# Self attention moved into the block and strand of cross attention and expert choice, with mixer or spectrum beside all three

### Which function is being tuned?

```python
x = _layernorm(x + _L0_attn_ref(x, ...))     # "mixer": a state-space scan with 4 heads
x = _layernorm(x + _L0_xattn_ref(x, ctx))    # "cross attention", 16 heads of width 8, 154 context tokens
x = _layernorm(x + _L0_ffn_ref(x, ...))      # "expert choice": 2 of 8 experts per sequence
x = _layernorm(x + _L1_attn_ref(x, ...))     # "self attention"
x = _layernorm(x + _L1_xattn_ref(x, ...))    # "text": sparse cross attention, FFT convolution, FFN
x = _layernorm(x + _L1_ffn_ref(x, ...))      # "mixture": 2 hops of a mixture of 6 experts

def _L1_attn_ref(x, ...):                    # 16 heads of width 8
    Q = (x @ Wq.T + bq) ...; K = (x @ Wk.T + bk) ...; V = (x @ Wv.T + bv) ...
    scores = jnp.einsum('bhqd,bhkd->bhqk', Q, K) / jnp.sqrt(jnp.float32(hd))
    scores = scores + jax.nn.sigmoid(et_gate) * tp + is_gate    # tp: a bias by distance
    attn = jax.nn.softmax(scores, axis=-1)
    return jnp.matmul(attn, V) ... @ Wo.T + bo
```

### Which lines change?

Self attention becomes a stage, `attn_stage`, joined behind cross attention and expert choice in strand 1, in one block with the mixer or the spectrum as strand 0. Its tiles take the memory of cross attention's tiles, with some shared: six score buffers `p` instead of eight, ten unit buffers `pt`, and values summed by groups of four units instead of eight. The stacked operands come in two halves (`stack_halves`, which cross attention had already) instead of four quarters. In the last pass its scores use three PSUM banks instead of four, and the spectrum uses bank 7 alone: its transform is done in two halves. Weights of the second half are loaded in two parts, one beside the last pass and one beside the first text stage, with an empty block that waits for the second. The orders in `TURNS` are new.

```diff
-def attn1(nc, K, ps, X, s, tag, b, contexts, parts_dram, middle, fetch_next):
...
+NP, NPT = 6, 10
+def attn_tiles(nc, stack, tag):
...
+    for name, shape in (("vp", [P, T, HG, P]), ("mn", [P, NUNIT]), ("p", [P, NP, S]), ("pt", [P, NPT, T, P]),
+                        ("rs", [P, T, NH])):
+        tiles[name] = sb(name, shape)
...
+def attn_stage(K, ps, C, X, s, before, banks_free, sides, contexts, middle, parts_dram, b, fetch_next):
...
+    TURN, VALUES = sides, sides + 3
...
+    def tensor(eng):
+        def scores(n):
...
+            if n >= sides:
+                eng.wait_ge(s["mn"], n - sides + 1)
+            eng.matmul(ps[:, n % sides, :], qs[:, HG * j + g, t * P:(t + 1) * P], ks[:, HG * j + g, :], start=True,
+                       stop=True).then_inc(s["sc"], 1)
+        def turn(n):
+            if n == 0 and banks_free:
+                eng.wait_ge(*banks_free)
+            eng.wait_ge(s["p"], n + 1)
...
+        def values(u, k):
...
+                mm = eng.matmul(ps[32 * g:32 * g + 32, VALUES, t * P:(t + 1) * P],
+                                vp[:, k, j, 32 * g:32 * g + 32], pt[:, (4 * u + g) % NPT, k, :],
...
+        yield
+        eng.wait_ge(*before)
+        eng.matmul(ps[:, 0, :], K["a1_wq"][:, :], X[:, :], start=True, stop=True).then_inc(s["proj"], 1)
+        eng.matmul(ps[:, 1, :], K["a1_wk"][:, :], X[:, :], start=True, stop=True).then_inc(s["proj"], 1)
+        yield
...
+        for n in range(sides):
+            yield
+            scores(n)
+        for n in range(NUNIT):
+            if n + sides < NUNIT:
+                yield
+                scores(n + sides)
+            yield
+            turn(n)
+            if n >= 6 and n % 4 >= 2:
+                for k in (0, 1) if n % 4 == 2 else (2, 3):
+                    yield
+                    values(n // 4 - 1, k)
...
+    def sync(eng):
...
+        stack_halves(eng, s, parts, (qs, ks), parts_dram)
...
 def spectrum_stage(...)
-    KS, F0, F1 = 4, 5, 6
+    BANK, NB = 7, NF // P // T
...
-        for f in range(NF // P):
-            for k in range(T):
-                mm = eng.matmul(ps[:, F0 + f // T, (f % T) * P:(f % T + 1) * P],
-                                K["fwd"][:, k, f * P:(f + 1) * P], ks[:, k, :], start=(k == 0), stop=(k == T - 1))
-        mm.then_inc(s["kf"], 1)
+        for half in range(NB):
+            if half:
+                yield
+                eng.wait_ge(s["kfc"], half)
+            for f in range(half * T, (half + 1) * T):
+                for k in range(T):
+                    mm = eng.matmul(ps[:, BANK, (f % T) * P:(f % T + 1) * P], K["fwd"][:, k, f * P:(f + 1) * P],
+                                    ks[:, k, :], start=(k == 0), stop=(k == T - 1))
+            mm.then_inc(s["kf"], 1)
...
 TURNS = {
     "mixer": {
-        "tensor": ((1,1), (0,5), (1,4), (0,3), (1,4), (0,1), (1,19), (0,1), (1,5), (0,2), (1,1), (0,2), (1,3),
-            (0,2), (1,17), (0,1), (1,4), (0,1), (1,20), (0,2), (1,1), (0,2), (1,1), (0,2), (1,1), (0,2), (1,1),
-            (0,3), (1,1), (0,3), (1,1), (0,2), (1,1), (0,2), (1,1), (0,1), (1,10), (0,1), (1,8), (0,1), (1,1)),
+        "tensor": ((0,1), (1,1), (0,10), (1,1), (0,1), (1,2), (0,1), (1,1), (0,1), (1,4), (0,1), (1,3), (0,1),
+            (1,37), (0,1), (1,1), (0,1), (1,3), (0,1), (1,2), (0,1), (1,1), (0,1), (1,1), (0,1), (1,2), (0,2),
+            (1,1), (0,1), (1,1), (0,1), (1,3), (0,1), (1,1), (0,1), (1,2), (0,1), (1,8), (0,1), (1,4), (0,1), (1,1),
+            (0,1), (1,3), (0,2), (1,1), (0,3), (1,1), (0,1), (1,7), (0,1), (1,209)),
...
     "spectrum": {
-        "tensor": ((0,1), (1,78), (0,1), (1,1), (0,1), (1,4), (0,1), (1,1), (0,1), (1,19), (0,1), (1,2)),
+        "tensor": ((1,4), (0,1), (1,75), (0,1), (1,5), (0,1), (1,20), (0,1), (1,3), (0,1), (1,1), (0,1), (1,193),
+            (0,1)),
-        "vector": ((0,2), (1,6), (0,5), (1,43), (0,15), (1,3), (0,1), (1,1), (0,1), (1,2), (0,2), (1,14), (0,1),
-            (1,2), (0,1), (1,2)),
+        "vector": ((0,1), (1,3), (0,1), (1,1), (0,3), (1,2), (0,1), (1,43), (0,11), (1,1), (0,2), (1,15), (0,1),
+            (1,2), (0,2), (1,2), (0,2), (1,2), (0,2), (1,10), (0,1), (1,19), (0,1), (1,85), (0,1)),
...
+        def crossed(own, tag, b, banks_free, sides, fetch_next):
+            with ExitStack() as before:
+                crossing = cross_tiles(nc, before, "c0" + tag)
+                chosen = choice_tiles(nc, before, "ec0" + tag, crossing)
+            tiles = attn_tiles(nc, own, "a1" + tag)
...
+            return in_turn(in_turn(one, two), three), one["read"]
...
         with nc.Fori(0, B - 1) as b:
             with ExitStack() as scope:
                 tiles = mixer_tiles(nc, scope, "mix")
-                crossing = cross_tiles(nc, scope, "c0")
-                cross = cross_of(crossing, choice_tiles(nc, scope, "ec0", crossing))
-                run_block(nc, TURNS.get("mixer", {}), mixer_of(tiles, None, cross["read"]), cross)
-                clear(s_mixer, *s_cross)
-            attn1(nc, K, ps, X, s_attn, "a1", b, contexts, parts_dram, middle,
-                  lambda eng: fetch_first(eng, (b + 2) % B, b + 1))
-            clear(s_attn, {"first": s_io["first"]})
+                mixer = mixer_of(tiles, None, None)
+                cross, read = crossed(scope, "", b, mixer["written"], 4, lambda eng: fetch_context(eng, b + 1))
+                mixer = mixer_of(tiles, lambda eng: fetch_x(eng, (b + 2) % B), read)
+                run_block(nc, TURNS.get("mixer", {}), mixer, cross)
+            clear(s_mixer, *s_cross, s_attn, fetched)
+            nc.all_engine_barrier(sem_only=True)
...
+            cross, _ = crossed(scope, "z", B - 1, None, 3, None)
...
-        attn1(nc, K, ps, X, s_attn, "a1z", B - 1, contexts, parts_dram, middle, load_late)
...
         run_block(nc, {}, text_of(0, None))
+        with nc.Block(no_gpsimd_drain=True) as block:
+            @block.sync
+            def _(eng):
+                eng.wait_ge(s_set["mixture"], 16 * len(mixture_late))
```

More of the change, by code:

```diff
@@ L404, in split_vector @@
     eng.tensor_tensor(parts[:, 2, :], x[:, :], parts[:, 1, :], ALU.subtract).then_inc(sem, 1)
[L407 to L422, removed]
 A_SEMS = ("small proj raw ssq ss rstd ne ex ln1 sp lam adt v q ang qc qn w theta fr trig zx zr sin cosr bh ch ch2 ltd ltm e1 "
@@ L1288, in in_turn @@
     return {engine: joined(first[engine], second[engine]) for engine in ("tensor", "scalar", "gpsimd", "vector", "sync")}
-D_SEMS = STACK_SEMS + "kept_x proj vp sc mn p tm pt pta pv rex rt rtb ot sent chain"
+D_SEMS = "qf kf qs ks kept j0 j2 kept_x proj vp sc mn p tm pt pta pv rex rt rtb ot sent re"
 QL, QH = 16, 32
-def attn1(nc, K, ps, X, s, tag, b, contexts, parts_dram, middle, fetch_next):
[L1296 to L1338, removed]
-            for k in range(T):
[L1340 to L1361, removed]
-                for k in range(T):
[L1363 to L1376, removed]
-                mm.then_inc(s["pv"], 1)
[L1379 to L1399, removed]
@@ new lines, with sb @@
+UNITS = [(j, t, g) for j in range(HG) for t in range(T) for g in range(4)]
+NUNIT = len(UNITS)
+NGROUP = NUNIT // 4
+NP, NPT = 6, 10
+BY_ACT = [n % 2 == 1 for n in range(NUNIT)]
+ACTS = [sum(BY_ACT[:n + 1]) for n in range(NUNIT)]
+def attn_tiles(nc, stack, tag):
+    def sb(name, shape, dt=F32):
+        return stack.enter_context(nc.sbuf_tensor(f"{tag}_{name}", shape, dt))
+    tiles = {}
+    for name, shape in (("vp", [P, T, HG, P]), ("mn", [P, NUNIT]), ("p", [P, NP, S]), ("pt", [P, NPT, T, P]),
+                        ("rs", [P, T, NH])):
+        tiles[name] = sb(name, shape)
+    tiles["qs"], tiles["ks"] = sb("qs", [ROWS, NH, S], BF16), sb("ks", [ROWS, NH, S], BF16)
+    wide = tiles["pt"][:, :, :, :].rearrange("p a k q -> p (a k q)")
+    tiles["qf"], tiles["kf"] = wide[:, 0:S], wide[:, S:2 * S]
+    flat = tiles["p"][:, :, :].rearrange("p a n -> p (a n)")
+    late = flat.bitcast(BF16)
+    tiles["qparts"] = late[:, 0:3 * S].rearrange("p (a n) -> p a n", a=3)
+    tiles["kparts"] = late[:, 3 * S:6 * S].rearrange("p (a n) -> p a n", a=3)
+    tiles["rex"] = flat[:, 0:S].rearrange("p (t n) -> p t n", t=T)
+    tiles["rt"] = flat[:, S:2 * S]
+    tiles["ot"] = flat[:, 2 * S:3 * S].rearrange("p (a b) -> p a b", a=QL)
+    return tiles
@@ new lines, in attn_stage, with emptied, empty, scalar @@
+def attn_stage(K, ps, C, X, s, before, banks_free, sides, contexts, middle, parts_dram, b, fetch_next):
+    vp, mn, p, pt, rs, rex, rt, ot = [C[n] for n in ("vp", "mn", "p", "pt", "rs", "rex", "rt", "ot")]
+    qs, ks, qf, kf = [C[n] for n in ("qs", "ks", "qf", "kf")]
+    parts = [C["qparts"], C["kparts"]]
+    TURN, VALUES = sides, sides + 3
+    scale = float(DH) ** -0.5
+    def emptied(eng, n):
+        eng.wait_ge(s["pta"] if BY_ACT[n] else s["pt"], ACTS[n] if BY_ACT[n] else n + 1 - ACTS[n])
+    def empty(eng, copy, n, sem):
+        j, t, g = UNITS[n]
+        eng.wait_ge(s["tm"], n + 1)
+        if n >= NPT:
```

(242 more changed lines are left out.)

80 lines of the change are left out of this document (15 added, 65 removed).

### Where does the old version spend its time?

How to read it: one execution, slowest core, us unless ns; L and a number is a source line. 1 busy time by engine, 2 the same in 40 slices (tenths; PEclk the granted TensorE clock), 3 DMA queues, 4 the chain that set the end, 5 groups by cost and what they waited for, 6 DMA issues and landing times. The chain is left out here.

```text
span 1659.2 us, 22063 instructions
## 1 busy us (share of the span) xinstructions
PE 1217.9 (73%) x7208; PEld 697.8 (42%) x7208; DVE 1066.6 (64%) x3480; ACT 799.2 (48%) x1664; POOL 152.9 (9%) x214
## 2 busy tenths in 40 slices
PE   4658759668759387687186596466888789789787
PEld 3533526433436244355023364353463454445332
DVE  5556549575569475387896395844976694695544
ACT  4225339543459343386242296322845555463544
POOL 2213000022000130000200000020020020011000
PEclk9668869778879679789576898667989789798878
DMA  2010011000020100111100131100000000000000
GB/s 100 1 56 1 26 54 38 21 38 1 26 85 6 44 13 16 44 58 37 71 1 28 40 104 53 35 1 1 15 1 1 22 0 0 22 0 0 7 1 6
DMA packets 33856, 44.57 MB, mean 27 GB/s; under 512 B 13778, under 2 KB 24260, under 8 KB 32790
## 3 DMA queue, kind: packets, MB, share of 16 engines
q1 hardware_dynamic: 33750, 43.26, 7.7%
HBM read 34.90 MB, written 8.36 MB: 26 GB/s over the span
## 5 line engine op out<-in xcount | busy, mean ns | idle before, releaser
L1402 ACT ACTIVATE a_p<-a_p,a_mn 128x512 f32<-128x512 f32 x192 | 136.8, 714 | 46.3 <-DVE a_mn L1431 46.2
L1431 DVE CUSTOM_DVE_ANT_0 a_p<-ps,nbias 128x512 f32<-128x512 f32 x192 | 125.8, 686 | 45.3 <-PE ps L1355 45.0
L1363 PE MATMUL ps<-k_small,a_p 128*128 128x128 f32 x768 | 121.0, 282 | 3.9 <-DVE a_pt L1331 3.0
L1355 PE MATMUL ps<-a_ks,a_qs 72*128 72x512 bf16 x192 | 76.7, 412 | 47.4 <-DMA a_qs<-q_parts 47.4
L1363 PEld LDWEIGHTS ps<-k_small,a_p 128*128 128x128 f32 x768 | 93.6, 145 | 41.8 <-issue 16.8
L2334 DVE TENSOR_TENSOR e_h<-e_h,e_g 128x512 f32<-128x512 f32 x64 | 44.0, 688 | 70.7 <-ACT e_g L2250 70.7
L2242 ACT ACTIVATE e_h<-ps,k_cols 128x512 f32<-128x512 f32 x64 | 43.7, 683 | 77.0 <-PE ps L2156 56.1
L1331 DVE COPY a_pt<-ps 128x512 f32<-128x512 f32 x96 | 66.0, 688 | 3.5 <-PE ps L1363 3.5
L1927 POOL TENSOR_SCALAR c_dg<-k_small,c_r 128x128 f32<-128x128 f32 x48 | 28.4, 610 | 387.1 <-DVE c_r L2012 387.1
L2250 ACT ACTIVATE e_g<-ps,k_cols 128x512 f32<-128x512 f32 x64 | 43.9, 687 | 36.2 <-PE ps L2164 35.9
L938 PE MATMUL ps<-c_ks,c_qs 72*128 72x154 bf16 x192 | 28.9, 279 | 43.3 <-DMA c_qs<-cross_q_parts 39.2
(11 more groups left out here) (613 smaller groups left out, 3029.6 us busy)
## 6 DMA issues: line engine op xcount, KB each, us to landing
c_qs<-cross_q_parts SPq DMA_DIRECT2D x6, 576.0 KB
a_ks<-k_parts SPq DMA_DIRECT2D x36, 96.0 KB
a_qs<-q_parts SPq DMA_DIRECT2D x12, 288.0 KB
k_fwd<-in_fwd SPq DMA_DIRECT2D x1, 2048.0 KB, 8.4
k_inv<-in_inv SPq DMA_DIRECT2D x1, 2048.0 KB, 8.8
c_pt<-in_experts SPq DMA_DIRECT2D x6, 258.0 KB, 3.0
c_pt<-in_experts SPq DMA_DIRECT2D x6, 256.0 KB, 3.3
xin<-in_x SPq DMA_DIRECT2D x5, 256.0 KB, 5.8
```

Source lines behind the costliest of these rows:

```text
L1355: eng.matmul(ps[:, g, :], qs[:, HG * j + g, t * P:(t + 1) * P], ks[:, HG * j + g, :], start=True, stop=True).then_inc(s["sc"], 1)
L1363: mm = eng.transpose(ps[:, 4 + n % 3, k * P:(k + 1) * P], p[:, n % 8, k * P:(k + 1) * P], K["ident"])
L1402: eng.activation(p[:, n % 8, :], p[:, n % 8, :], ACT.Exp, bias=mn[:, n:n + 1], scale=-1.0, accum_out=rs[:, t, h:h + 1]).then_inc(s["p"], 1)
L1431: eng.tensor_tensor_reduce(p[:, n % 8, :], ps[:, g, :], K["nbias"][:, at:at + S], 1.0, 3.0e38, ALU.add, ALU.min, mn[:, n:n + 1]).then_inc( ...
```

### How fast was the old version?

| | |
|---|---|
| median of 3 runs | 1659.23 us (1658.31 to 1661.86) |
| profiled execution, its own time | 1661.07 us |
| its span in the trace | 1659.2 us |
| PE (TensorE) busy | 1217.9 us, 73% |
| DVE (VectorE) busy | 1066.6 us, 64% |
| ACT (ScalarE) busy | 799.2 us, 48% |
| POOL (GpSimd) busy | 152.9 us, 9% |
| mean granted TensorE clock | 0.816 of full speed |

### What did the forecast say?

Self attention's 88 us was taken as a dense 64 us core, PE, DVE and ACT over 90% busy, behind a 24 us entry awaiting stacked operands. 1659 - 9 (loop passes) - 16 (spectrum) + 2 (late weights) = 1636 us, range 1612 to 1656.

### Faster or slower?

New time over old: 1.0078, so slower.

The changed kernel takes 1673.7 us (median of 6 runs, 1666.66 to 1676.36) against 1659.24 us for the kernel before: 1.0078 times as long, 95% interval 1.0062 to 1.0094. It is slower, by 0.8%. The profiled execution took 1666.66 us, the shortest of the six; its span in the trace is 1664.9 us, 5.7 us more than before.

A forecast was written before the change was run, and what follows sets the result against it.

The forecast's parts named there:

- Loading in two halves costs some 2 us a pass: Self attention's entry: stacks loaded in two halves, not four quarters, make the first score wait some 2 us beyond 16.41 us.
- The merge removes only the crossing between the blocks, 0.79 us, and self attention's entry stays empty: Start of self attention: PE's first projection loses its 0.79 us wait; mixer stays beside cross attention and choice, 24 us entry stays.
- The new order of the mixer saves 4 to 5 us a pass: Loop passes: ten mixer pieces go ahead of cross attention's first scores, into its load wait, for an estimated 4 to 5 us.
- The spectrum's block comes down by 16 us: Spectrum pass: transform split between self attention's entry and behind its last transposes; block falls to the mixer's length, minus 16 us.
- One more block for the late weights costs 2 us: Second half of the kernel: one more block for the late weights adds 2 us.
- At worst the saturated core behind the entry stretches by 5 us a pass: Strongest opposing case: fewer score buffers and banks, later first half stretch four passes' core; mixer order saves nothing; 1665 us.
- The sign: Whole kernel: faster by over 0.2% at 0.82, within 0.2% at 0.07, slower by over 0.2% at 0.11.

### Why was the prediction wrong?

The forecast was 1636 us and faster; measured were 1673.7 us and slower. The main cause is the load of self attention's stacked operands in two halves instead of four quarters: the first score waits for the whole first piece, 1,152 KB instead of 576 KB, and the empty stretch from the first load to the first score grew from 10.4 to 11.2 us before to 17.6 to 17.8 us after, in each of four passes. Two runs show it from both sides. The kernel before with the halves alone took 1687.4 us, 26 us more; the changed kernel with the quarters put back took 1648.0 us, 26 us less.

Point by point:

- *Loading in two halves costs some 2 us a pass.* This step failed. The mechanism was right, the size was not: 6.5 to 7.3 us, more than three times as much. The sum also charged it in the three passes of the loop alone, 6 us, and put it at nothing in the pass with the spectrum; it cost 26 us by the two runs and 28 us in the trace. The figure was a guess, though the profile before had what was needed: during these loads it moved 59 to 63 GB/s with a DMA share of 0.16 to 0.17. As an estimate, 1,152 KB at that rate take 19 to 20 us, not far from the 17.7 us measured. By the difference of the two traces the second 576 KB took 6.5 us in the second pass, 90 GB/s (576 x 1024 bytes / 6.54 us). After the change, the share in the empty stretch is 0.18, close to 3 engines of 16 (0.1875). With the rows reordered so that 8 rows stand outermost instead of 3 copies, the share rose to 0.45 (8 of 16 would be 0.5), the stretch fell to 10.3 us, and the kernel with its halves took 1647.2 us. The Trainium skill, "DMA: Bandwidth & Descriptors", section "Rules for kernel authors", states this rule: an outermost dimension of size c below 16, such as a leading zero-stride broadcast of c copies, confines the whole DMA to at most c engines. By that rule the trace agrees, with 0.18 and 0.45; the profile does not show single engines here.
- *The merge removes only the crossing between the blocks, 0.79 us, and self attention's entry stays empty.* Right, and too mild: in the loop no mixer piece went there, and from the first projection to the first score the entry grew from 21.0 us (456.42 to 477.42) to 29.3 us (454.20 to 483.52).
- *The new order of the mixer saves 4 to 5 us a pass.* Right in kind, too large in size: mixer, cross attention and choice took 121.6 us instead of 128.2. But self attention's way to its first load took 1.8 us more, and the loop's end and the next pass's start 3.2 us more, so that without the stacks a pass gained 1.9 us in the trace. Neither was in the sum; 2 us of the 3.2 are the stretch up to cross attention's first store, which now also holds the mixer's first matmuls, ahead of cross attention's projections.
- *The spectrum's block comes down by 16 us.* Right in kind, and more: 150.9 to 127.8 us, 23 us, of which self attention's way to its first load, where more of the spectrum's matmuls now lie, gave back 2.1.
- *One more block for the late weights costs 2 us.* Wrong in mechanism. The cost lies ahead of the first text block, where the block that fetches its input ends only after the last of the added loads has been issued, some of them held up for up to 3.1 us. The first matmul came 13.9 us after the first fetch instead of 6.7. With these loads moved into the text block the kernel took 1667.95 us, 5.8 us less, and from the first fetch to the end it took 629.7 us against 630.0 before, with the added block still in it.
- *At worst the saturated core behind the entry stretches by 5 us a pass, by the fewer score buffers and banks.* It did not: 69.8 us against 70.1 in the loop, 70.3 against 69.6 in the last pass.

With both costs taken away, the quarters put back and the late weights loaded inside the first text block, the kernel took 1637.9 us, some 22 us under the kernel before. The forecast had put the gains of the merge and the spectrum at some 31 us (about 5 in each of three passes, and 16), so they came out at two thirds of that, too little from the loop and more from the spectrum. That this kernel lies near the forecast of 1636 us is luck: the forecast held 8 us for the two costs that this kernel does not have. The sign was lost to the load in halves, written off as 2 us a pass.

The trace accounts for 5.7 us of the 14.5 us between the medians, because the profiled execution was the shortest of six. A second trace of the same kernel was 7.1 us longer, spread over several stretches; its cause is open.

### What carries over to other kernels?

When a load is cut into fewer and larger pieces, price the first consumer's wait: bytes of its first piece by the rate that the trace shows for that very load, and not a guess. A DMA share that stands at a small fraction such as 3/16 while nothing else runs asks for a look at the outermost dimension of the access pattern. A transfer that nobody needs yet still costs if its issue stands ahead of a block's end.

### What did the runs show of the hardware?

Reordering 72 rows so that the outermost dimension of each load was 8 instead of 3 took the rate in the same waiting stretch from 73 to 140 GB/s and the DMA share from 0.18 to 0.45, and the stretch from 17.71 to 10.25 us, with the same bytes and 12 issues instead of 8 in a pass.

An issue on the sync engine's queue that mostly takes 0.4 us took 3.06 us in one trace and 5.23 us in another for the same 384 KB load, behind the 2,048 KB load of the inverse transform and the others ahead of it. It does not take that load to slow it: in the kernel before, where the same issue came behind self attention's stacks and smaller weights, it took 3.25 us, and with the late weights moved into the text block, 4.6 us behind that load instead of 1.5, it took 0.63 us. It was not tried what holds it up.
